# Pooled attention: the running sums over tokens as two fp32r products with fp32r masks, the weighted rows split into a high part and the exact rest

## The edit

Two fp32r copies of the masks are made once on VectorE. The weighted rows of each tile are still written in fp32; ScalarE then copies them into an fp32r tile (the high part), VectorE subtracts that from them into a second fp32r tile (the rest), and TensorE multiplies the mask with both and adds the results in the same bank. So each fp32 product becomes two fp32r products, and TensorE now waits for the split instead of the weighted rows. In ScalarE's stream the three copies of a sum stand behind its three exponentials, and in VectorE's the three subtractions stand behind the three weighted rows.

```diff
@@ -965,7 +965,7 @@
 def attn_phase(s, made):
     sem = s["sem"]
     if made is None:
-        names = ["aw_load", "wqT_tr", "wqT_done", "fold_mm", "aw_ready", "aw_rep", "avar_done", "arstd_done", "u_done", "gt_tr", "gt_done",
+        names = ["aw_load", "wqT_tr", "wqT_done", "fold_mm", "aw_ready", "aw_rep", "masks_ready", "wq_hi", "kw_hi", "wq_split", "kw_split", "avar_done", "arstd_done", "u_done", "gt_tr", "gt_done",
                  "aproj_done", "kv_done", "max1_done", "exp1_done", "wq_done", "cum1_done", "m_done", "t2_tr", "mt_done", "klog_done",
                  "kl_done", "max2_done", "exp2_done", "kw_done", "cum2_done", "attn_out", "attn_chain", "attn_waited"]
         return {n: sem(n) for n in names}
@@ -980,6 +980,10 @@
     QA = sb("a_qa", [P, 2, TPB, 2, D])
     KV = sb("a_kv", [P, 2, TPB, 2, D])
     WQ = sb("a_weighted_q", [P, TPB, D])
+    WQP = [sb(f"a_weighted_q_{x}", [P, TPB, D], F32R) for x in ("hi", "lo")]
+    KWP = [sb(f"a_weighted_k_{x}", [P, TPB, D], F32R) for x in ("hi", "lo")]
+    tri_r = sb("a_tri", [P, P], F32R)
+    ones_r = sb("a_ones", [P, P], F32R)
     Mx = sb("a_mixed", [P, TPB, D])
     MT = sb("a_mixedT", [P, TPB, DC, P])
     KL = sb("a_klog", [P, TPB, D])
@@ -1032,6 +1036,7 @@
                 last = nc.tensor.matmul(ps[:, 2, 0:D], BQR[:, mc, :], WQA[:, mc, :], start=(mc == 0), stop=(mc == DC - 1))
             last.then_inc(g["fold_mm"], 1)
             pe.wait_ge(g["aw_ready"], START + 4)
+            pe.wait_ge(g["masks_ready"], START + 2)
 
             def rows_to_columns(b, u, j):
                 n = b * TPB + j
@@ -1054,9 +1059,10 @@
             def running_sum(b, j, bank, src, ready):
 
                 pe.wait_ge(g[ready], START + b * TPB + j + 1)
-                for i in range(j):
-                    nc.tensor.matmul(ps[:, bank, 0:D], ones, src[:, i, :], start=(i == 0), stop=False)
-                return nc.tensor.matmul(ps[:, bank, 0:D], tri, src[:, j, :], start=(j == 0), stop=True)
+                for i in range(j + 1):
+                    for x in range(2):
+                        last = nc.tensor.matmul(ps[:, bank, 0:D], (tri_r if i == j else ones_r)[:], src[x][:, i, :], start=((i, x) == (0, 0)), stop=((i, x) == (j, 1)))
+                return last
 
             def mixed_transpose(b, j):
                 n = b * TPB + j
@@ -1072,7 +1078,7 @@
                     pe.wait_ge(g["attn_out"], START + b * TPB - 1 + j)
                 else:
                     pe.wait_ge(g["m_done"], START + b * TPB + 1)
-                running_sum(b, j, turn_bank(u, j), WQ, "wq_done").then_inc(g["cum1_done"], 1)
+                running_sum(b, j, turn_bank(u, j), WQP, "wq_split").then_inc(g["cum1_done"], 1)
 
             def key_logits(b, u, j):
                 pe.wait_ge(g["mt_done"], START + b * TPB + j + 1)
@@ -1089,7 +1095,7 @@
                     pe.wait_ge(g["kl_done"], START + b * TPB + j + 2)
                 else:
                     pe.wait_ge(g["attn_out"], START + b * TPB + 1)
-                running_sum(b, j, turn_bank(u, 2 * TPB + j), KW, "kw_done").then_inc(g["cum2_done"], 1)
+                running_sum(b, j, turn_bank(u, 2 * TPB + j), KWP, "kw_split").then_inc(g["cum2_done"], 1)
 
             def body(b, u, fixed):
 
@@ -1138,6 +1144,10 @@
                 act.wait_ge(g[ready], START + b * TPB + j + 1)
                 nc.scalar.activation(src, src, ACT.Exp, bias=NM[:, i, j:j + 1], accum_out=SM[:, i, j:j + 1]).then_inc(g[count], 1)
 
+            def weighted_hi(b, j, src, to, ready, count):
+                act.wait_ge(g[ready], START + b * TPB + j + 1)
+                nc.scalar.activation(to[0][:, j, :], src[:, j, :], ACT.Copy).then_inc(g[count], 1)
+
             def body(b, u, fixed):
                 more = fixed is None or fixed < B - 1
                 if more:
@@ -1145,6 +1155,8 @@
                     columns_out(b + 1, 1)
                 for j in range(TPB):
                     softmax(b, j, 0, QA[:, u, j, 1, :], "max1_done", "exp1_done")
+                for j in range(TPB):
+                    weighted_hi(b, j, WQ, WQP, "wq_done", "wq_hi")
                 if more:
                     columns_out(b + 1, 2)
                 for j in range(TPB):
@@ -1154,6 +1166,8 @@
                     nc.scalar.activation(MT[:, j, :, :].rearrange("p c n -> p (c n)"), ps[:, 4, 0:D], ACT.Copy).then_inc(g["mt_done"], 1)
                 for j in range(TPB):
                     softmax(b, j, 1, KL[:, j, :], "max2_done", "exp2_done")
+                for j in range(TPB):
+                    weighted_hi(b, j, KW, KWP, "kw_done", "kw_hi")
 
             def before():
                 for j in range(TPB):
@@ -1171,6 +1185,8 @@
 
             nc.vector.tensor_scalar(out=W[:, :, 1, :], in0=ps[:, 1, :].rearrange("p (c n) -> p c n", n=D), scalar1=SCALE, scalar2=None, op0=ALU.mult).then_inc(g["aw_ready"], 1)
             dve.wait_ge(g["fold_mm"], START + 2)
+            nc.vector.tensor_copy(tri_r[:], tri).then_inc(g["masks_ready"], 1)
+            nc.vector.tensor_copy(ones_r[:], ones).then_inc(g["masks_ready"], 1)
             ch.begin(0)
             ch.link(nc.vector.tensor_tensor(out=BI[:, 1, :], in0=ps[:, 2, 0:D], in1=BI[:, 1, :], op=ALU.add))
             nc.vector.tensor_scalar(out=BI[:, 1, :], in0=BI[:, 1, :], scalar1=SCALE, scalar2=None, op0=ALU.mult).then_inc(g["aw_ready"], 1)
@@ -1210,6 +1226,10 @@
                 ch.link(nc.vector.reciprocal(SM[:, i, j:j + 1], SM[:, i, j:j + 1]))
                 nc.vector.scalar_tensor_tensor(out=to, in0=e, scalar=SM[:, i, j:j + 1], in1=x, op0=ALU.mult, op1=ALU.mult).then_inc(g[count], 1)
 
+            def weighted_lo(b, j, src, to, ready, count):
+                dve.wait_ge(g[ready], START + b * TPB + j + 1)
+                nc.vector.tensor_tensor(out=to[1][:, j, :], in0=src[:, j, :], in1=to[0][:, j, :].bitcast(F32), op=ALU.subtract).then_inc(g[count], 1)
+
             def body(b, u, fixed):
 
                 ch.begin(PRE + 4 * TPB + b * 5 * TPB - (2 * TPB if fixed == B - 1 else 0))
@@ -1218,6 +1238,8 @@
                     nc.vector.tensor_reduce(out=NM[:, 0, j:j + 1], in_=QA[:, u, j, 1, :], op=ALU.max, axis=AX.X, negate=True).then_inc(g["max1_done"], 1)
                 for j in range(TPB):
                     weigh(b, j, 0, QA[:, u, j, 1, :], QA[:, u, j, 0, :], WQ[:, j, :], "exp1_done", "wq_done")
+                for j in range(TPB):
+                    weighted_lo(b, j, WQ, WQP, "wq_hi", "wq_split")
                 more = fixed is None or fixed < B - 1
                 for j in range(TPB):
                     dve.wait_ge(g["cum1_done"], START + b * TPB + j + 1)
@@ -1236,6 +1258,8 @@
                     nc.vector.tensor_reduce(out=NM[:, 1, j:j + 1], in_=KL[:, j, :], op=ALU.max, axis=AX.X, negate=True).then_inc(g["max2_done"], 1)
                 for j in range(TPB):
                     weigh(b, j, 1, KL[:, j, :], Mx[:, j, :], KW[:, j, :], "exp2_done", "kw_done")
+                for j in range(TPB):
+                    weighted_lo(b, j, KW, KWP, "kw_hi", "kw_split")
                 if more:
                     add_biases(b + 1, 1 - u, 2)
                 for j in range(TPB):
```

## The program it belongs to

```python
h = _layernorm(hidden_states, gamma, beta)
query = h @ Wq + bq
keys = h @ Wk + bk
values = h @ Wv + bv
scaling = jnp.arange(1, S + 1, dtype=h.dtype).reshape(1, S, 1)
query_weight = jax.nn.softmax((query @ Wqa + bqa) * inv_sqrt_d, axis=-1)
pooled_query = jnp.cumsum(query_weight * query, axis=1) / scaling
mixed_keys = pooled_query * keys
keys_weight = jax.nn.softmax((mixed_keys @ Wka + bka) * inv_sqrt_d, axis=-1)
pooled_keys = jnp.cumsum(keys_weight * mixed_keys, axis=1) / scaling
return pooled_keys * values
```

## Baseline

| what | value |
| --- | --- |
| time, median of 3 (lowest to highest) | 1611.79 us (1610.41 to 1615.99) |
| the profiled execution, its time and its span | 1615.94 us, 1613.7 us |
| busy, whole span | PE 79%, weight load 57%, DVE 51%, ACT 29%, POOL 17% |
| mean granted TensorE clock | 0.88 |
| first and last product of the running sums | start at 812.8 and 994.7 us |

### Its profile

How to read it: one execution, slowest core, us unless ns; L and a number is a source line. 1 busy time by engine, 2 the same in 40 slices (tenths; PEclk the granted TensorE clock), 3 DMA queues, 4 the chain that set the end, 5 groups by cost and what they waited for, 6 DMA issues and landing times. The chain is left out here.

```text
span 1613.7 us, 19810 instructions
## 1 busy us (share of the span) xinstructions
PE 1271.1 (79%) x7115; PEld 917.7 (57%) x7115; DVE 828.3 (51%) x1797; ACT 463.4 (29%) x1009; POOL 281.8 (17%) x253
## 2 busy tenths in 40 slices
PE   5885789999999999997688885800798989989920
PEld 3653456564646566564454553700698888988920
DVE  2785446574646465553477776320535444454323
ACT  1111233433343433332022221300433334243300
POOL 2000001010101010010100001065303331233046
PEclk9896689999999999998799998555799999999965
DMA  3062000003002100000000001422212323123034
GB/s 85 20 196 49 1 1 1 1 1 95 1 1 84 12 1 1 1 1 0 1 1 0 0 1 65 183 72 96 77 53 74 101 76 101 37 88 93 22 111 148
DMA packets 58440, 78.75 MB, mean 49 GB/s; under 512 B 10752, under 2 KB 50816, under 8 KB 57856
## 3 DMA queue, kind: packets, MB, share of 16 engines
q1 hardware_dynamic: 51792, 63.83, 13.4%
q0 software_dynamic: 4992, 13.64, 2.8%
q10 hardware_dynamic: 1584, 0.33, 0.1%
HBM read 52.62 MB, written 25.17 MB: 48 GB/s over the span
## 5 line engine op out<-in xcount | busy, mean ns | idle before, releaser
L1612 DVE TENSOR_TENSOR gelu_lo<-gelu_raw,gelu_hi 128x480 fp32r<-128x480 f32 x128 | 123.1, 969 | 105.1 <-ACT gelu_hi L1587 105.1
L1559 PE MATMUL banks<-w_proj_hi,gelu_hi 128*120 128x256 f32 x512 | 148.8, 291 | 0.0
L1559 PE MATMUL banks<-w_proj_hi,gelu_lo 128*120 128x256 f32 x512 | 147.4, 288 | 0.0
L1559 PE MATMUL banks<-w_proj_lo,gelu_hi 128*120 128x256 f32 x512 | 146.9, 287 | 0.0
L857 DVE TENSOR_REDUCE neg_max<-banks 128x8 f32<-128x1024 f32 x64 | 78.2, 1223 | 127.8 <-PE banks L564 127.8
L622 PE MATMUL banks<-h1T,w 128*128 128x512 f32 x256 | 130.2, 641 | 0.5 <-ACT h1T L766 0.5
L1585 ACT ACTIVATE gelu_raw<-banks 128x480 f32<-128x480 f32 x128 | 73.0, 570 | 190.5 <-PE banks L1548 178.6
L633 PE MATMUL banks<-w,ff1T 128*128 128x256 f32 x512 | 121.4, 384 | 0.8 <-ACT ff1T L772 0.8
L1548 PE MATMUL banks<-x_expertT_hi,w_fc_hi 128*128 128x480 f32 x256 | 99.5, 389 | 8.7 <-DVE x_expertT_lo L1606 6.8
L633 PEld LDWEIGHTS banks<-w,ff1T 128*128 128x128 f32 x512 | 94.5, 190 | 17.8 <-issue 4.6
L1538 PE MATMUL banks<-consts,x_expert 120*128 120x120 f32 x128 | 19.4, 304 | 105.4 <-DMA x_expert<-dispatched 105.4
(11 more groups left out here) (216 smaller groups left out, 2440.3 us busy)
## 6 DMA issues: line engine op xcount, KB each, us to landing
w<-in_L_txt_W SPq DMA_DIRECT2D x8, 1024.0 KB, 8.5
w_raw<-in_L_ffn_c_fc SPq DMA_DIRECT2D x8, 1024.0 KB, 7.9
w_raw<-in_L_ffn_c_proj SPq DMA_DIRECT2D x8, 1024.0 KB, 11.1
dispatched<-zeros SPq DMA_DIRECT2D x4, 1920.0 KB, 12.6
x_expert<-dispatched SPq DMA_DIRECT2D x16, 480.0 KB, 6.7
expert_out<-y_rows SPq DMA_DIRECT2D x16, 480.0 KB, 3.9
out<-hidden SPq DMA_DIRECT2D x24, 128.0 KB, 1.9
tok_x<-in_x SPq DMA_DIRECT2D x8, 256.0 KB, 3.5
```

The lines of the kernel that those rows point to most:

```text
L1559: last = nc.tensor.matmul(ps[0:CT, 5 + t % 2, 0:D], GH[x][:, h, m, t * CT:(t + 1) * CT], PJ[slot][y][:, m, :], start=((m, x, y) == (0, 0, ...
L1612: nc.vector.tensor_tensor(out=GH[1][:, h, m, :], in0=G4[:, m % 4, :], in1=GH[0][:, h, m, :].bitcast(F32), op=ALU.subtract).then_inc(g["g_s ...
```

## On the chip

Change in run time: +0.49%.

The changed kernel took 1621.77 us (median of 16 runs, 1612.35 to 1627.19), the kernel before 1612.83 us in the same comparisons (16 runs, 1607.92 to 1616.41). The ratio is 1.0049 with a 95% interval of 1.0034 to 1.0064: slower by half a per cent, about 8 us. The profiled execution took 1616.64 us with a span of 1614.8 us, at the low end of its runs. Its span is only 1.1 us above that of before, because its text phase, which the change does not touch, ended sooner: the first statistics of pooled attention start at 781.7 us, before at 788.0 us. So the phase must be measured by itself. From that first instruction to the start of the last output row it is 214.2 us, before 207.6 us.

A forecast was written before the change was run, and what follows sets the result against it. No engine alone bounds the attention loop; VectorE is nearly always busy. About +0.25 us per sequence (2 us for eight), +1.5 us last sequence, +0.5 us mask copies: +4 us at most, +3 us likely, 1614.5 us, range 1608 to 1621 us.

The forecast's parts named there:

- the products: TensorE's sums in the attention loop: an fp32 product of 256 columns costs 0.43 us, two fp32r products 0.24 us.
- the query side: Query sums per sequence: subtractions fill about 1.8 us of VectorE idle, tile 2's sum is shorter; ends 0.2 to 0.4 us earlier.
- the key side: Key sums per sequence: subtractions of 1.3 us fill 0.78 us of VectorE idle before the biases; the other 0.5 us lengthens.
- The last sequence: End of the attention loop: no projections to hide behind, about +1.5 us more.
- Slower by dearer subtractions: VectorE: subtractions cost 0.55 us, not 0.43 us, and tile 2's waits show; +0.6 to 0.8 us per sequence, 1620 us; slower: 0.33.
- Faster to 1606 us: TensorE's projections are the real bound, so 0.58 us saved twice comes through: 1606 us; faster by over 0.3%: 0.17.

## Looking back

### Why the prediction was half right: the products and the query side held, the clock was left out and the key side had the wrong sign

The prediction said 1614.5 us, most likely no change, in a range of 1608 to 1621 us. Measured was a ratio of 1.0049 (1.0034 to 1.0064), which on the 1611.79 us of the kernel before is 1619.7 us: inside the range near its upper end, but slower, not unchanged. The median of the runs, 1621.77 us, lies just above the range.

**The main cause, which the prediction did not have.** The prediction added up instruction times at full clock: it took for granted that the granted clock of the kernel before, 1.00 in the six turns measured here, would stay. The change shortens the last key sum from 1.3 to 0.7 us. That sum stands between two waits of TensorE, for the output row that frees its bank and for ScalarE's copy of the next transposed rows. With the longer idle time in front of it (1.69 us against 1.05 us) the granted clock falls to 0.50 around the start of the next projection, in every turn of the traced execution, and the projection's eight products take 4.81 to 6.34 us instead of 3.60 us. Over six turns the clock is 0.91 and the time 149.29 us against 144.45 us. With five idle-time products per sequence added to the changed kernel (fp32 products that nobody reads, put where TensorE waits) the clock is 1.00 and the six turns take 140.42 us. The dips thus cost 8.9 us in these six turns; without them the change gains 4.0 us there. The whole kernel with these products takes 0.9970 (0.9955 to 0.9985) of the kernel before. The Trainium skill, page TensorE: Matmul & The Clock Gate, section "A second HAM failure mode: psum-queue depth-cycling", says that short idle times between groups of products can be enough to make the clock swing between its full and its half rate; the trace agrees, with 1.00 and 0.50 as the two levels.

**Where it comes from.** With the change on the query sums only, the clock stays at 1.00 and a turn takes 24.16 us instead of 24.37 us (whole kernel 0.9988, 0.9970 to 1.0005, not clear of no change). With the change on the key sums only, the clock falls in most turns and they take up to 26.81 us, but 23.91 us in the one full turn without a dip (whole kernel 1.0037, 1.0019 to 1.0054). At full clock both sides gain, 0.21 and 0.46 us, which add to 0.67 us, beside 0.65 us for the whole change with the idle-time products. The 0.46 us rests on one turn.

**The products: right.** An fp32 product of 256 columns costs 0.43 us and two fp32r ones 0.24 us; that is what they cost in the changed loop at full clock.

**The query side: right.** Forecast was a gain of 0.2 to 0.4 us per sequence, measured 0.21 us. The reason given holds too: VectorE's three waits for the query sums, together 1.8 us, are largely filled by subtractions that occupy it for 1.01 us, and with the change on the query sums alone the wait for tile 2 is 0.57 us instead of 0.81 us.

**The key side: the wrong sign.** Forecast was a loss of about 0.5 us per sequence: three subtractions of 0.43 us, less 0.78 us of idle that they fill. Two terms were off. The subtractions were charged by the duration of one; back to back one starts every 0.34 us, three take 1.01 us and not 1.29 us, which is 0.56 us too much over the six of a sequence. And the 0.58 us saved on the last key sum was given no credit there, though on TensorE the next projection and then the query sums stand behind it, and VectorE waits for the query sums. In the undisturbed turn with the change on the key sums alone, VectorE's stream from the key weights to the output row is 0.14 us longer, and from there to the first product with a query sum 0.59 us shorter: that is the gain of 0.46 us. With TensorE's part of the change alone (the shorter sums, without copies and subtractions), undisturbed turns are 1.35 us shorter; with the vector part alone (copies and subtractions, but the old fp32 sums) they are 0.72 us longer and the clock stays at 1.00. The sum of both is a gain of 0.63 us where the prediction had a loss of 0.25 us. The Trainium skill, page VectorE: DVE Perf Modes, section "The TRN2 errata — SBUF-src ops pay a fixed extra latency per instruction", gives (N+151)/0.96 ns for one fp32 tensor_tensor add, which for 256 columns makes an estimate of 424 ns; the trace has 419 ns for the duration and 0.34 us from start to start, and the second is the one that a stream pays.

**The last sequence: near in size, in part by luck.** With no projections to hide behind, about 1.5 us more were forecast; it takes 22.48 us instead of 20.51 us, 2.0 us. But its granted clock is 0.74 against 0.92 before, which the forecast did not have. The vector part alone made it 2.8 us longer and TensorE's part alone 2.3 us shorter, together 0.5 us; that the clock makes up the rest is likely, not shown.

**The named ways to the other side.** Slower by dearer subtractions did not happen, they were cheaper. Faster to 1606 us because the saved time of TensorE comes through happens only in part at full clock: 0.65 us a sequence, and not twice 0.58 us. The kernel with the idle-time products took 1607.48 us beside 1614.51 us before, but the nearness to 1606 us is luck: in its trace attention is only 1.2 us shorter, as its last sequence is 3.0 us longer. The result was slower for a third reason, that the time saved on TensorE lowered its clock.

**What stays open.** The two traces of the changed kernel account for 6.8 and 6.9 us in attention, against the one trace of the kernel before; the comparison of all runs says 5.5 to 10.3 us. The runs spread over 15 us with the mean granted clock between 0.866 and 0.876, the slower the lower, and both traces are of faster runs. Whether the others have more or longer dips, in attention or elsewhere, no trace here shows. The phases that the change does not touch vary between the traces too: attention begins between 781.7 and 788.1 us, and what follows it takes 615.0 to 618.8 us; so differences of a few us between whole kernels cannot be put down to attention. Nor do the runs separate the longer wait in front of the last key sum from the shorter sum itself, or from its products being fp32r: the idle-time products changed both waits at once. Nor do the runs tell why one turn keeps its clock and the next, with the same instructions, does not.

### What to carry to other kernels

Before TensorE work is taken out of a loop whose granted clock is 1.00, look at the waits on either side of it: where the work stands between two waits, taking it away can let the clock fall for the long products behind it, and here that cost 8.9 us against a gain of 4.0 us in six turns. Measure such a change by the length of one turn and its granted clock, not by busy shares or the span of one execution; if the clock has fallen, a few idle-time products before the waits tell what a turn is worth at full clock. They are not free where TensorE is not waiting: in the last sequence here three of them made VectorE wait 2.56 us. Price an instruction in a stream by the distance of starts, not by its duration.

### What the runs showed of the hardware

- Added TensorE work made the changed kernel faster: five fp32 products per sequence whose result nobody reads, and the ratio to the kernel before went from 1.0049 to 0.9970; six turns went from 149.29 to 140.42 us.
- The same instructions took 23.05 us in one turn at clock 1.00 and 25.84 us in the next at 0.87, and 23.91 us against 26.81 us in another kernel. Which turns dip, and for how long, repeated between two executions of the changed kernel, whose full turns agree within 0.03 us.
- Three independent VectorE subtractions of 256 columns in a row overlap: each is 0.42 us long, and they start 0.34 us apart.
